# The background work of a feed-forward stage assigned to other sites, and the block selection moved from its end into sites

## What was changed

The three weights' units are put four to a site (sites 2 to 7) instead of two (sites 2 to 13). The low units move from sites 11 to 14 to 6 to 9, the vhp units and the copy of the norms from 15 to 10, and the bisection from 16 to 23 to 11 to 18. The selection's loop is split: its 32 units stand in sites 18 to 23, four or six in each; only the DMAs through DRAM stay behind the last quarter. Each selection unit's transpose has one more wait, for the ScalarE operations issued until then.

```diff
@@ -447,22 +447,26 @@
                     bis_hi[:, :], bis_hi[:, :], bis_cnt[:, :], ALU.add))
                 r.wait("tensor", "sDV", ndv_u)
 
-            def emit_sel_all():
+            def emit_sel_thr():
                 r.emit("vector", lambda e: e.tensor_copy(thr[:, :], bis_lo[:, :]))
-                for b in range(NBH):
-                    r.emit("vector", lambda e, b=b: e.tensor_scalar(
-                        sel_buf[:, :], norm_all[0:64, b * 64:(b + 1) * 64],
-                        thr[0:64, b:b + 1], None, ALU.is_ge))
-                    ndv_s = r.emit("vector", lambda e, b=b: e.tensor_scalar(
-                        bsm_all[:, b * 64:(b + 1) * 64], sel_buf[:, :], 1.0, -BIGNEG,
-                        ALU.subtract, ALU.mult))
-                    r.wait("tensor", "sDV", ndv_s)
-                    npe_s = r.emit("tensor", lambda e: e.transpose(
-                        pB1s[0:64, 0:64], sel_buf[:, :], id_f[0:64, 0:64]))
-                    r.wait("vector", "sPE", npe_s)
-                    ndv_s2 = r.emit("vector", lambda e, b=b: e.tensor_copy(
-                        selT_all[:, b * 64:(b + 1) * 64], pB1s[0:64, 0:64]))
-                    r.wait("tensor", "sDV", ndv_s2)
+
+            def emit_sel_b(b):
+                r.emit("vector", lambda e, b=b: e.tensor_scalar(
+                    sel_buf[:, :], norm_all[0:64, b * 64:(b + 1) * 64],
+                    thr[0:64, b:b + 1], None, ALU.is_ge))
+                ndv_s = r.emit("vector", lambda e, b=b: e.tensor_scalar(
+                    bsm_all[:, b * 64:(b + 1) * 64], sel_buf[:, :], 1.0, -BIGNEG,
+                    ALU.subtract, ALU.mult))
+                r.wait("tensor", "sDV", ndv_s)
+                r.wait("tensor", "sAC", r.cnt["sAC"])
+                npe_s = r.emit("tensor", lambda e: e.transpose(
+                    pB1s[0:64, 0:64], sel_buf[:, :], id_f[0:64, 0:64]))
+                r.wait("vector", "sPE", npe_s)
+                ndv_s2 = r.emit("vector", lambda e, b=b: e.tensor_copy(
+                    selT_all[:, b * 64:(b + 1) * 64], pB1s[0:64, 0:64]))
+                r.wait("tensor", "sDV", ndv_s2)
+
+            def emit_sel_post():
                 r.wait("sync", "sDV", r.cnt["sDV"])
                 nT1 = r.emit("sync", lambda e: e.dma_start(selT_dram, selT_all[:, :]))
                 r.wait("sync", "sSY", nT1)
...
@@ -554,29 +557,28 @@
                 site_work.setdefault(si, []).append(fn)
 
             for j, tag in enumerate(("q", "k", "v")):
-                base = 2 + j * 4
-                for ch in range(4):
-                    for d2 in (0, 1):
-                        d = ch * 2 + d2
-                        addw(base + ch,
-                             lambda tag=tag, d=d: wpd_proc(tag, d))
-                        if d + 2 < 8:
-                            addw(base + ch,
-                                 lambda tag=tag, d=d: wpd_load(tag, d + 2))
+                base = 2 + j * 2
+                for ch in range(8):
+                    d = ch
+                    addw(base + ch // 4, lambda tag=tag, d=d: wpd_proc(tag, d))
+                    if d + 2 < 8:
+                        addw(base + ch // 4,
+                             lambda tag=tag, d=d: wpd_load(tag, d + 2))
                 nxt = {"q": "k", "k": "v", "v": None}[tag]
                 if nxt is not None:
-                    addw(base + 3, lambda nxt=nxt: wpd_load(nxt, 0))
-                    addw(base + 3, lambda nxt=nxt: wpd_load(nxt, 1))
-            for j, si in enumerate((11, 12, 13, 14)):
+                    addw(base + 1, lambda nxt=nxt: wpd_load(nxt, 0))
+                    addw(base + 1, lambda nxt=nxt: wpd_load(nxt, 1))
+            for j, si in enumerate((6, 7, 8, 9)):
                 for bb in bh_list[j * 8:(j + 1) * 8]:
                     addw(si, lambda bb=bb: emit_low_bh(*bb))
             for bb in bh_list:
-                addw(15, lambda bb=bb: emit_vhp_bh(*bb))
-            addw(15, emit_nb128)
-            for si in range(16, 24):
-                for it in range((si - 16) * 8, (si - 16) * 8 + 8):
-                    if it < N_BISECT:
-                        addw(si, lambda it=it: emit_bisect_iter(it))
+                addw(10, lambda bb=bb: emit_vhp_bh(*bb))
+            addw(10, emit_nb128)
+            for it in range(N_BISECT):
+                addw(11 + it // 8, lambda it=it: emit_bisect_iter(it))
+            addw(18, emit_sel_thr)
+            for b2 in range(NBH):
+                addw(18 + (2 + b2) // 6, lambda b2=b2: emit_sel_b(b2))
 
             def do_site(si):
                 for fn in site_work.get(si, ()):
...
@@ -673,7 +675,7 @@
                                                        ptile2[p][:, :]))
                 do_site(Q * 3 + 2)
                 r.barrier()
-            emit_sel_all()
+            emit_sel_post()
             r.barrier()
             if debug:
                 r.emit("gpsimd", lambda e: e.dma_start(dbg["d_norm"], norm_all[0:64, 0:128]))
```

## What the kernel has to compute

```python
low = einsum('bnd,bmd->bnm', Qh, Kh) * SCALE      # block means of Q and K
row_max = low.max(-1, keepdims=True)
norm = low - row_max + band * 5000.0
thresh = top_k(norm.reshape(Bm, n * n), NUM_BLOCK)[0][:, -1]
hi_mask = (norm >= thresh[:, None, None])
...
r = sigmoid(xr @ W_r.T)
k = xk @ W_k.T
out = r * (square(relu(k)) @ W_v.T)
x = x + attention(xn) + ffn(xn)
```

## The kernel as it stood

| | |
|---|---|
| time, median of 2 runs | 5671.51 us (5669.52 to 5673.5) |
| the profiled execution | 5671.7 us, span 5670.1 us |
| spans of the 8 cores | 5630.2 to 5670.1 us, granted clock 0.767 to 0.774 |
| PE, DVE, ACT, POOL busy | 55%, 44%, 30%, 5% of the span |
| chain that ended last | PE 36%, DVE 22%, DMA 16%, ACT 13%, issue 11% |
| feed-forward matmuls (L528) | 1536, 422 ns each |
| fourth and last row-tile of quarters 0 to 7 sent to DRAM at | 548, 698, 847, 995, 1200, 1558, 1813, 2071 us |

### Its profile

How to read it: one execution, slowest core, us unless ns; L and a number is a source line. 1 busy time by engine, 2 the same in 40 slices (tenths; PEclk the granted TensorE clock), 3 DMA queues, 4 the chain that set the end, 5 groups by cost and what they waited for, 6 DMA issues and landing times.

```text
span 5670.1 us, 57782 instructions; the slowest of 8 cores (5630.2 to 5670.1 us)
## 1 busy us (share of the span) xinstructions
PE 3131.1 (55%) x11513; PEld 1108.0 (20%) x11513; DVE 2488.9 (44%) x5263; ACT 1708.6 (30%) x2627; POOL 307.2 (5%) x343
## 2 busy tenths in 40 slices
PE   1114444330223224776776776776777776777776
PEld 0011221110111111222222222222122122222122
DVE  3332222320454542652752752742752753653643
ACT  2300000000000001354354354354355355355245
POOL 0000000002000000000000000000000000000000
PEclk9998777665656656788787788778788789788678
DMA  1143333210101101110110110110110110110100
GB/s 62 60 78 80 73 70 69 49 41 3 36 17 37 30 17 32 29 23 16 25 27 16 23 29 16 23 29 14 25 29 12 27 29 12 27 28 5 29 19 17
DMA packets 517452, 181.72 MB, mean 32 GB/s; under 512 B 494954, under 2 KB 496146, under 8 KB 516946
## 3 DMA queue, kind: packets, MB, share of 16 engines
q1 hardware_dynamic: 482386, 130.46, 10.2%
q0 software_dynamic: 34752, 47.57, 4.5%
HBM read 142.23 MB, written 39.34 MB: 32 GB/s over the span
## 4 chain that ended last, share of the span: by engine, by line
PE 36%; DVE 22%; DMA 16%; ACT 13%; issue 11%; DVEq 1%; ACTq 1%; POOL 0%; SPq 0%; POOLq 0%
PE pS L896 9%; DVE bm L822 8%; PE pO L864 7%; ACT aT L911 7%; PE pA L811 7%; PE pA L1057 4%; DMA fW<-wT_k 3%; PE pA L528 3%; PE pA L1118 2%; DMA fW<-wT_v 2%; ACT stage L992 2%; DMA fW<-wT_r 2%; DMA nb<-norm_all 2%; DVE fA L513 2%; DVE bis_ge L421 1%
## 5 line engine op out<-in xcount | busy, mean ns | idle before, releaser
L822 DVE TENSOR_REDUCE bm<-pA 128x16 f32<-128x512 f32 x1664 | 1151.2, 692 | 610.0 <-PE pA L811 479.1
L911 ACT ACTIVATE aT<-pS 128x1024 bf16<-128x1024 f32 x1024 | 1048.7, 1024 | 779.8 <-PE pS L896 736.4
L864 PE MATMUL pO<-aT,vtm 128*65 128x512 bf16 x2048 | 705.8, 431 | 308.8 <-ACT aT L911 307.8
L811 PE MATMUL pA<-ktp,qtp 64*128 64x512 bf16 x1664 | 684.3, 423 | 309.8 <-ACT aT L911 104.2
L896 PE MATMUL pS<-rhsc,lhsc 128*128 128x512 bf16 x2048 | 718.5, 440 | 0.0
L528 PE MATMUL pA<-fA,fW 128*128 128x512 bf16 x1536 | 406.8, 422 | 536.8 <-DVE fA L513 343.2
L864 PEld LDWEIGHTS pO<-aT,vtm 128*65 128x65 bf16 x2048 | 235.6, 123 | 648.1 <-issue 500.7
L822 DVE TENSOR_REDUCE bm<-pO 128x16 f32<-128x512 f32 x384 | 265.6, 692 | 206.9 <-PE pO L811 172.8
L811 PEld LDWEIGHTS pA<-ktp,qtp 64*128 64x128 bf16 x1664 | 151.5, 95 | 880.2 <-issue 876.6
L528 PEld LDWEIGHTS pA<-fA,fW 128*128 128x128 bf16 x1536 | 154.4, 106 | 781.9 <-issue 662.2
L633 ACT ACTIVATE fA<-fB 128x512 bf16<-128x512 bf16 x64 | 40.3, 629 | 868.0 <-DVE bis_hi L446 534.2
(11 more groups left out here) (150 smaller groups left out, 2410.2 us busy)
## 6 DMA issues: line engine op xcount, KB each, us to landing
xtile<-x SPq DMA_DIRECT2D x64, 512.0 KB
fW<-wT_r SPq DMA_DIRECT2D x64, 256.0 KB
fW<-wT_k SPq DMA_DIRECT2D x64, 256.0 KB
fW<-wT_v SPq DMA_DIRECT2D x64, 256.0 KB
out<-stage SPq DMA_DIRECT2D x32, 512.0 KB
rhsc<-qtp POOLq DMA_DIRECT2D x32, 256.0 KB, 3.6
lhsc<-ktp POOLq DMA_DIRECT2D x32, 256.0 KB, 2.9
bx<-bsm_dram POOLq DMA_DIRECT2D x32, 256.0 KB, 7.6
```

The source lines that it names most:

```text
L811: e.matmul(pap, qtp[p0:p0 + 64, ts0 + t * 128:ts0 + (t + 1) * 128], ktp[p0:p0 + 64, ts0 + kq * 512:ts0 + (kq + 1) * 512], start=True, stop ...
L822: e.tensor_reduce(bmp[:, kq * 16:(kq + 1) * 16], pap.rearrange("p (k e) -> p k e", e=32), axis=AX.X, op=ALU.max))
L864: e.matmul(pO[0:65, sl * 512:(sl + 1) * 512], vtm[:, (sq * 16 + k) * 130 + hip * 65: (sq * 16 + k) * 130 + hip * 65 + 65], aT[bpar][:, sl ...
L911: e.activation(aT[bpar][:, :], pS[bpar][:, :], AF.Exp, scale=0.125))
```

## Expected

The prediction took the feed-forward stage to be bound by weight slices on one serialized DMA queue plus background units whose engines take turns. Its sum was 5671.5 - 28 (regrouping) - 10 (norms) = 5633 us, range 5595 to 5668.

## On the chip

Faster: a run takes 0.9% less time than it did.

| | before | after |
|---|---|---|
| time, median | 5673.75 us (10 runs) | 5629.43 us (11 runs) |
| ratio, 95% interval | | 0.991 (0.9887 to 0.9933) |
| profiled execution, slowest core's span | 5670.1 us | 5639.2 us |
| mean span of the 8 cores in it | 5649.3 us | 5613.3 us |
| the same mean, median over the runs of the ratios | 5656.4 us (28 runs beside the experiments) | 5610.2 us (11 runs) |

Medians are of all runs; ratios leave out runs in which one die ran longer at a lower granted clock. The stage is counted from its first matmul to the first DMA behind the selection (lhsc from eall), in the timeline of each core. It takes 36.2 us less, and its slowest core after is faster than its fastest before. What follows it, the attention stage, takes the same time in these two profiles. The kernel is faster by 0.9%: it takes 5629 us, where 5633 was forecast.

A forecast was written before the change was run, and what follows sets the result against it.

The forecast's parts named there:

- The regrouping: Feed-forward stage, weight units four to a site: the wait behind prefetched slices is paid once per site, saving about 28 us.
- the saving of a pair of sites: Feed-forward weight sites: a two-unit site costs about 16 us, third and fourth units together 11 us; six pairs at 16 - 11.
- The copy of the norms: Feed-forward stage, new site: ScalarE's squares and two matmul groups run while the copies hold VectorE, hiding an estimated 10 us.
- No gain from moving the selection: Feed-forward tail: the 48 us of block selection run in turns in the late sites too, so no gain is counted.
- The way to the other side: Weight sites: each added unit pays 8.90 us again, four cost 40 us against 32, kernel about 5709 us; no separate chance.

## Review

### Why the prediction was right

The forecast was 5633 us, the measured median 5629.43, ratio 0.991 (0.9887 to 0.9933). **The main cause: the weight units run four to a site instead of two, so half as many sites pay for a copy that waits behind prefetched weight slices.** With that regrouping alone the kernel took 5647.79 us (ratio 0.9944), and the feed-forward stage, in the mean of the 8 cores, 1687.6 us for 1711.5: 23.9 of the 36.2 us that the whole change takes from it. That the total came so close is in part luck: the regrouping was put too high and the moved selection too low, and the two errors offset each other.

**The regrouping, forecast at 28 us: right, with a term too large.** The mechanism was that the second unit's copy waits 8.90 us, because the first unit's store stands behind three slices in one queue, and that a run of four pays this once. The slices ahead of that store, before the change:

```profile
591.52 7.43 SPq L521 DMA_DIRECT2D fW<-wT_k  x3
```

The timeline after shows idle times of 8.76, 1.72 and 3.62 us before the second to fourth copies. With a second buffer for the stored weight and all work where it was, the second copy waited 1.31 us and the stage took 54.9 us less. The term that was mis-sized is the saving of a pair of sites. The forecast took 16 us for a site of two units and 11 us for two units more, and counted the difference six times as about 28 us (six times 5 is 30). A pair saves 2 x 15.2 - 24.7 = 5.7 us between phases, where two units cost 15.2 us and four 24.7, but only 2 x 10.4 - 19.8 = 1.0 at a quarter's end, where they cost 10.4 and 19.8. Four of the twelve old sites and two of the six new ones stand there. These prices make 4 x 5.7 + 2 x 1.0, about 25 us. Added up directly, the stretches of the old weight sites between phases take 21.9 us less and those at a quarter's end 1.3 us more, together 20.6 of the 23.9. The other 3.3 lie in stretches without a weight unit, most of them in the one with sites 21 and 22 (151.5 us for 155.3), and why is open. At a quarter's end another queue sets the time, as the timeline after shows:

```profile
559.13 1.01 PE L303 MATMUL pT<-id_bf,wbuf 128*128 128x128 bf16 x8 [3.89 <-DMA wbuf<-w_q]
...
569.10 0.53 POOL L292 DMA_DIRECT2D wbuf<-w_q  x1 [4.32 <-DMA wbuf<-w_q]
...
573.44 0.35 DVE L511 TENSOR_SCALAR fA<-xnT,mucol1m_r 128x512 bf16<-128x512 bf16 x1 [5.73 <-DMA wbuf<-w_q]
```

The third unit waits for its cast load, and the barrier holds the next mix until the last load has landed. Each further unit there costs the pitch of those loads, about 5 us, whether grouped or not.

**The copy of the norms, forecast at 10 us: right.** VectorE waits for 64 DMAs in either place. Before, the mix stood next on it and everything behind waited:

```profile
1433.75 0.36 DVE L508 TENSOR_SCALAR fA<-xnT,mucol1m_k 128x512 bf16<-128x512 bf16 x1 [142.59 <-DMA nb<-norm_all]
```

After, the squares of ScalarE and two groups of matmuls run meanwhile. With the copy put one site earlier, ahead of the mix again, the stage took 9.9 us more, and the kernel 5645.65 us. The DMAs of 8 KB follow one another in 2.2 us (63 steps from 1099.89 to 1239.00), each waiting for the one before. The Trainium skill, "DMA: Bandwidth & Descriptors", section "Anatomy of one DMA — SWDGE (gpsimd) path", gives such a DMA a fixed part of about 2.0 us; by its rate 8 KB add some 0.02 us, an estimate. The trace, with 2.2 us, agrees.

**No gain from moving the selection: near for the whole change, too low for this part.** The forecast held that a unit's time adds to the phase wherever it stands. The eye-catching part of the change takes 48 us off the end of the stage, and between phases the chain of compare, transpose and copy does cost its 1.5 us again (12 units in sites 21 and 22 added 17.7 us). At a quarter's end it does not: there it runs in part beside the stores of the row-tiles (six units in site 20 added 6.5). With the selection put back behind the last quarter the stage took 1681.7 us, only 6.4 more than with it in the sites: the end grows by 47.2 us and the sites shrink by 40.2. The 7 us between these were hidden beside stores, most of them beside the last. Two bisection steps that hid about as much there had to leave, so the forecast is near for the whole: 36.2 - 23.9 - 9.9 leaves 2.4 us for everything else. By time the selection counts for more, 5645.96 us with it put back for 5629.43, and the stage does not show where.

**The way to the other side**, that each added unit pays the 8.90 us again, did not come: the third copy waited 1.72 us, the fourth 3.62. Its sum was off too: six times 8 us on 5671.5 is 5719 us, and 5709 only with the 10 us of the norms already taken off.

What stays open: the ratio stands for 38 to 64 us of the 5671.5, and the profiles, one execution of each kernel, show 36 in the stage and nothing in the rest. The spans of all the runs say more. Their mean over the 8 cores, in the median of the runs that the ratios use:

| kernel | mean span | runs |
|---|---|---|
| before | 5656.4 us | 28 |
| the whole change | 5610.2 us | 11 |
| the regrouping alone | 5629.6 us | 11 |
| the change, the copy of the norms one site earlier | 5625.1 us | 12 |
| the change, the selection back at the end | 5624.5 us | 10 |
| before, with the second buffer | 5581.4 us | 3 |

By these the change is worth 46 us, the regrouping 27, the place of the copy 15 and the moved selection 14, in the order that the stage gives. The runs with the selection back (5618 to 5631 us) and those of the whole change (5607 to 5615) do not overlap, though they were not taken side by side; the kernel before had medians of 5674.67 and 5673.75 us beside the one and the other. So of the moved selection's 14 us only 6.4 have a place in the trace, and its gain is not shown to be small. The rest behind the stage varied from 3477 to 3494 us, in the mean of the cores, between profiles of kernels with the same attention code; whether it hides the missing few is not shown. Of the 79 us that the ratio gives the kernel with the second buffer, 54.9 are shown in the stage and 4.3 ahead of it, where the feed-forward weights go through the same units.

### What to carry to other kernels

Moving a serial chain of engines taking turns off the end gains what it finds to run beside: of 48 us moved, the stage gained 6.4. Look for a wait in the new place that it can fill, and for what stood there before. Where a small copy waits long for a DMA, look at what stands ahead of that DMA in its queue. Paying the wait less often gave 23.9 us here; not waiting, by a second buffer of 2 KB a partition, gave 54.9 in the same stage with no work moved. The Trainium skill, "Trainium Kernel Development and Optimization", section "Best Practices", says "Double-buffer for performance"; the kernel with the second buffer bears it out, with these 54.9 us.

### What was not expected

The same weight unit had two prices by its place: 15.2 us for two units between phases, where a store stood behind slices, and 10.4 at a quarter's end, where the loads and the barrier set the time and where removing the store's wait changed nothing (the stretch with such a site took 66.9 us for 66.6). And the gains did not add up: 23.9, 9.9 and 6.4 make 40.2 for parts of a change that gave 36.2. The last site can account for such a gap, since the four selection units took the place of two bisection steps of which some 7 us had been hidden; no run put these steps back alone.
